# Attention: the product of probabilities and values once in a group instead of four times

## The edit

TensorE's order of a group has the four calls of `probs_v` behind one another at the end of the last step, behind the first `scores` tile that follows, instead of one call at the end of each step. The two waits ahead of the first call (that the probabilities are there, and that the bank was copied) move with it. The other engines' orders are the same.

```diff
+        BURST = 4
...
-                        if multiplying:
-                            if j == 0:
+                        if multiplying and (j + 1) % BURST == 0:
+                            if j == BURST - 1:
 
                                 pe.wait_ge(exp_done, (b * GROUPS + n) * GR)
                                 if behind(b, par, n, 2):
                                     pe.wait_ge(pv_copied, b * GROUPS + n - 1)
-                            probs_v(*multiplying, j, (n - 1) % 2)
+                            for i in range(j + 1 - BURST, j + 1):
+                                probs_v(*multiplying, i, (n - 1) % 2)
```

## What the kernel has to compute

```python
# x: (8, 512, 128), 16 heads of 8 channels
qkv = einsum('bld,ed->ble', x, w_qkv) + b_qkv            # split into q, k, v
attn = softmax(einsum('blhc,bmhc->bhlm', q, k) / sqrt(128))
heads = einsum('bhlm,bmhc->blhc', attn, v).reshape(b, l, d)
x = layernorm(x + (heads @ w_o.T + b_o + x))
# then a top-1 mixture of 8 experts (128 -> 512 -> 128, gelu), and
x = layernorm(x + ffn(x))
```

## Where the time went without the edit

| what | us |
|---|---|
| median of 3 runs | 623.0 |
| the profiled execution | 622.22 |
| its span | 620.5 |
| TensorE (PE) busy in the span | 559.8 (90%) |
| VectorE (DVE) busy | 434.0 (70%) |
| ScalarE (ACT) busy | 413.5 (67%) |
| span from 100 to 440 us (attention): PE, DVE, ACT busy | 336.44, 288.60, 254.52 of 340 |

### Its profile

The page is one execution under the profiler, slowest core; times in us unless marked ns, Lnnn a source line. Parts: engine busy times, 40 slices in busy tenths (PEclk is TensorE's granted clock), DMA queues, the critical chain, the costliest instruction groups (busy, mean ns, idle before and its releaser), DMA issues.

```text
span 620.5 us, 12357 instructions
## 1 busy us (share of the span) xinstructions
PE 559.8 (90%) x3285; PEld 260.4 (42%) x3286; DVE 434.0 (70%) x1005; ACT 413.5 (67%) x919; POOL 209.5 (34%) x356
## 2 busy tenths in 40 slices
PE   3598999999999999999989999999997769999980
PEld 1122333343343333334324433433334659887770
DVE  4689888888888888889778898887714624443341
ACT  2018778777867877786677677677793837776730
POOL 9203003033230603423151333305123165555552
PEclk8559999999999999999999999999998979999976
DMA  4702511610441261054117204609002511111100
GB/s 140 173 1 93 132 36 53 164 42 20 137 87 35 87 153 38 20 139 84 37 50 163 63 14 131 98 1 324 3 1 74 156 45 50 41 41 39 45 25 1
DMA packets 44168, 47.11 MB, mean 76 GB/s; under 512 B 11453, under 2 KB 35393, under 8 KB 44114
## 3 DMA queue, kind: packets, MB, share of 16 engines
q1 hardware_dynamic: 40210, 41.88, 26.2%
q0 software_dynamic: 2272, 4.24, 2.0%
q10 hardware_dynamic: 1632, 0.39, 0.3%
HBM read 30.28 MB, written 16.27 MB: 75 GB/s over the span
## 4 chain that ended last, share of the span: by engine, by line
PE 65%; DVE 10%; POOL 10%; issue 6%; DMA 3%; SPq 3%; ACT 1%; POOLq 0%; DVEq 0%
PE st_bank L548 19%; PE pv_bank L554 19%; PE s_bank L538 17%; POOL out_dram L1400 6%; DVE maxima L892 4%; POOL out_rstd L1411 3%; PE misc L502 2%; PE misc L567 2%; DVE probs L1218 2%; DVE out_stats L1224 1%; DMA q_stack<-shift_t 1%; DVE out_mean_var L1227 1%; POOL routed_rows L1306 1%; PE misc L586 1%; PE misc L522 1%
## 5 line engine op out<-in xcount | busy, mean ns | idle before, releaser
L892 DVE TENSOR_REDUCE maxima<-s_bank 128x1 f32<-128x512 f32 x512 | 329.5, 682 | 72.8 <-PE s_bank L538 67.6
L769 ACT ACTIVATE probs<-st_bank 128x512 f32<-128x512 f32 x512 | 282.5, 596 | 99.7 <-PE st_bank L548 89.9
L538 PE MATMUL s_bank<-k_stack,q_stack 96*128 96x512 bf16 x512 | 201.6, 396 | 13.9 <-DMA q_stack<-split_parts 10.1
L548 PE MATMUL st_bank<-q_stack,k_stack 128*128 128x512 bf16 x512 | 194.3, 384 | 3.6 <-ACT probs L769 2.3
L554 PE MATMUL pv_bank<-probs,v_stack 128*32 128x512 f32 x1024 | 135.7, 604 | 0.0
L548 PEld LDWEIGHTS st_bank<-q_stack,k_stack 128*128 128x128 bf16 x512 | 49.9, 99 | 145.0 <-ACT probs L769 75.1
L1341 POOL CAST shift<-maxima 128x16 bf16<-128x16 f32 x32 | 6.3, 196 | 229.0 <-DVE maxima L892 229.0
L538 PEld LDWEIGHTS s_bank<-k_stack,q_stack 96*128 96x128 bf16 x512 | 50.3, 99 | 68.8 <-DVE maxima L892 24.9
L864 ACT ACTIVATE probs<-s_bank,probs 128x128 f32<-128x128 f32 x156 | 44.6, 368 | 24.6 <-PE s_bank L697 17.6
L1400 POOL DMA_INDIRECT out_dram<-probs x39 | 40.4, 1035 | 52.9 <-DVE out_var L1229 46.7
L1218 DVE TENSOR_SCALAR probs<-probs,out_mean_var,out_rstd 128x128 f32<-128x128 f32 x39 | 13.5, 346 | 57.8 <-POOL out_rstd L1411 57.8
(11 more groups left out here) (134 smaller groups left out, 509.0 us busy)
## 6 DMA issues: line engine op xcount, KB each, us to landing
k_stack<-split_parts SPq DMA_DIRECT2D x96, 96.0 KB
q_stack<-split_parts SPq DMA_DIRECT2D x96, 96.0 KB
split_parts<-qk_parts SPq DMA_DIRECT2D x24, 256.0 KB, 2.1
routed_rows<-pad_rows SPq DMA_DIRECT2D x8, 325.0 KB
probs<-routed_rows SPq DMA_DIRECT2D x39, 65.0 KB, 1.8
xt_in<-in_x_t_dram SPq DMA_DIRECT2D x8, 256.0 KB, 2.8
x_in<-in_x_dram SPq DMA_DIRECT2D x8, 256.0 KB, 3.3
split_parts<-qk_parts SPq DMA_DIRECT2D x16, 128.0 KB, 2.0
```

The source lines that it names most:

```text
L538: nc.tensor.matmul(bank[:, :], q_stack[0:ROWS_S, par, h, i * P:(i + 1) * P], k_stack[0:ROWS_S, par, h, :], start=True, stop=True).then_inc ...
L548: nc.tensor.matmul(bank[:, :], k_stack[:, par, h, i * P:(i + 1) * P], q_stack[:, par, h, :], start=True, stop=True).then_inc(st_filled, 1)
L769: nc.scalar.activation(probs[:, n % 2, j, i, :], bank_of(st_bank, j, i)[0][:, :], ACT.Exp, scale=SCALE).then_inc(exp_done, 1)
L892: nc.vector.reduce_max(maxima[:, n % 2, j * TILES + i:j * TILES + i + 1], bank_of(s_bank, j, i)[0][:, :], AXIS_X).then_inc(s_reduced, 1)
```

## Timing with the edit

The edit cost 5.5% of the run time.

The changed kernel takes 657.32 us (median of 4 runs, 654.97 to 659.3) against 622.75 us: 1.0553 times as long, 95% interval 1.0514 to 1.0591. It is slower, as forecast, but by 34.6 us and not by 12, and outside the range of 621 to 650 us. The profiled execution has a span of 657.6 us.

What follows compares the result with a forecast made beforehand. TensorE bounds the kernel before; the change starves VectorE, so a group takes 14.1 instead of 13.66 us, 13 us over some 29 groups, plus perhaps 1 us in each of the last two: near 637, shaded to 635 us, range 621 to 650.

Steps and rivals of the forecast that it cites:

- TensorE sets the pace before, with about 2.1 us a group of slack for VectorE: Attention stage before the change: TensorE busy 13.66 us a group, VectorE 11.59, so VectorE has about 2.1 us of slack.
- The burst would save TensorE 0.7 us a group: Four product blocks in one piece take 3.7 instead of 4.36 us; were TensorE still the limit, a group falls to about 13.0.
- VectorE would idle 2.4 us in a burst: Per group: 3.7 us of burst less 1.7 us of filled tiles, plus 0.45 until a new tile, giving 14.0 us a group.
- Each kind of scores would hold up the other for 0.1 us a group outside the burst: Both kinds of scores stand in one order on TensorE and delay each other now and then: 0.1 us, making 14.1 a group.
- The sum: 14.1 instead of 13.66 us over some 29 full groups is 13 us; with the last two groups, near 637 us.
- The last two groups: Groups with no scores to reduce, where ScalarE is the limit: it loses perhaps 1 us in each.
- The other side, 605 us if VectorE's small operations filled the burst: VectorE idles under 1.5 us, TensorE stays the limit, kernel near 605 us; chance of faster by over 0.2%: 0.19.

## Review

### Why the prediction was right on the side and wrong on the size

**Main cause.** The product in one piece, the burst, keeps TensorE from filling score banks for 3.64 us in every group. VectorE, which holds at most three filled banks, runs dry in it: in four groups (one batch) of the steady stretch it was idle for 2.27 to 3.26 us behind each burst, 11.08 us together. It cannot make that up, because it has 45.3 us of work in these groups; the two are 56.4 us, and with its smaller gaps they make the 58.78 us that four groups now take, in place of 53.88. ScalarE starves in the same burst and is the second limit. Shown by taking their work away: with VectorE's maxima over half of each tile, the loss in four groups fell from 4.90 to 1.8 us against the old order with the same cut; with the exponentials halved as well it was gone, and four groups took 53.35 us. The kernel then took 606.64 us, though part of that gain is an earlier start: the first group's turn of the shifts came at 40.17 us, in place of 47.56 in the changed kernel. The halved maxima in the old order left its groups at 53.83 us, so it is the change that made VectorE the limit.

**TensorE sets the pace before, with about 2.1 us a group of slack for VectorE.** Right: TensorE was busy in 53.88 of 53.88 us, and halving VectorE's work there changed nothing in the groups. But the 13.66 us taken for a group came from a stretch that was no five whole groups: the last product of the fifth ended at 308.7 us, and the stretch was taken to 309.8 us. The regular group took 13.47 us.

**The burst would save TensorE 0.7 us a group.** Right in kind and a little less: the product's busy time fell by 16.9 us in 32 groups (135.7 to 118.8), 0.53 us a group. Between the old order with halved maxima and the new one with maxima and exponentials halved, TensorE's busy time fell from 53.83 to 51.05 us in four groups; 0.64 us of this are four records missing from the trace, and 2.14 us, 0.54 a group, is the saving. The Trainium skill, TensorEngine Tiling (Array Packing), section Key Properties, says that changing the tiling mode drains the engine. The trace agrees that a block costs more between products of another shape: a block of four heads' products is 1.06 us by itself, and 0.86 us as one more in a row (3.64 - 1.06, over three). No run here tells whether a drain is the reason.

**VectorE would idle 2.4 us in a burst.** Right mechanism, undersized: 2.77 us on average (11.08 over four). The forecast gave VectorE 1.7 us of filled tiles at the start of a burst and the first new one 0.45 us after its end. Measured, its lead, the time until it ran dry, was 1.63, 1.26, 1.95 and 0.96 us in the four bursts, 1.45 on average, and the new tile came 0.58 us after the end: 3.64 - 1.45 + 0.58 = 2.77. TensorE's other work (projections, transposes and the like, which share one bank) stands between its score tiles. When VectorE's reading of that bank was put one tile earlier, TensorE had waited 0.63 us for a score bank shortly ahead of the first burst, so that the three banks were full, and the lead was still only 1.50 us. In the four bursts the lead was the shorter the longer TensorE had waited ahead of them in its other work (0.51, 0.73, 0.37 and 0.84 us), but with that bank read earlier no such wait stood ahead of the first and the third burst, and the leads of 1.50 and 1.65 us were no longer. What makes them differ stays open.

**Each kind of scores would hold up the other for 0.1 us a group outside the burst.** This is the step that failed most. VectorE idled 0.54 us a group outside the bursts (2.16 over four). Of the 2.16 us, 1.33 stand behind TensorE's waits for ScalarE to read the one bank of other work: while TensorE waits in its single order, no score tile is filled. With the exponentials alone halved, 1.12 of these 1.33 us went and four groups took 1.11 us less. The other 0.83 us stand behind pieces of other work of 1.02 and 0.95 us that follow soon after a burst, when VectorE has no tiles in hand. VectorE's own late reading of that bank counts for less: one tile earlier, it gave back 0.50 us in four groups and 4.2 us of the whole time, as TensorE then waited for score banks instead.

**The sum.** Forecast 14.1 us a group, an increase of 0.44 us; measured 14.70, an increase of 1.23. Of the 0.79 us between, 0.19 are the base of 13.66 instead of 13.47 us, 0.37 the idleness in the burst, 0.44 that outside it and 0.06 gaps too short to be listed; VectorE's work, 0.26 us a group less than taken, goes the other way. The last two groups, in which ScalarE is the limit, lost 4.5 us together (26.86 us in place of 22.37 from the end of the product ahead of them to the start of the one behind them) where 2 were forecast. This last product began 36.4 us later than before, so 31.9 us had been lost ahead of the last two groups, where 13 were forecast; over some 29 groups that is 1.1 us each, a little less than in the batch shown. The forecast's own terms come to 638 us from the median of 623.0, not 637.

**The other side, 605 us if VectorE's small operations filled the burst.** They did not: with them VectorE was still idle for 2.27 us or more behind each of the four bursts.

The Trainium skill, TensorEngine Tiling (Array Packing), section PSUM Bottleneck, says that tiling speeds up TensorE but not the emptying of PSUM. Both orders tile the product alike, and the trace agrees in so far as the emptying of a score bank was no faster where the product cost less: 677 ns a tile, 682 before. What the change added is VectorE's idleness ahead of these banks, 37.4 us more (72.8 to 110.2).

### What to carry to other kernels

An engine with slack on average can still become the limit when its supply comes in pieces: compare the longest stretch in which nothing is made for it with the work that lies ready at the start of the stretch, not its busy share with the span. Short pieces of another kind of work between the tiles cost switches, here 0.5 us a group, but they are also the time in which the consumers catch up. The number of buffers gives the ready work only roughly: three banks were taken as 1.7 us of work at the start of a burst, and 0.96 to 1.95 us were there.

### What the runs showed that I had not expected

A block of products of four heads costs 1.06 us alone, two in a row 1.92 us and four 3.64 us, so 0.86 us each beyond the first.

Score tiles put between the four calls of the product made the kernel slower still (668.36 us): what stands in the burst is missing ahead of it.

Halving VectorE's maxima was worth 10 us to the old order, in which TensorE is never idle in the groups. Most of it came at the start: the turn of shifts in the very first group stood 7.3 us earlier (40.62 in place of 47.93 us).
